# Expert blocks of 256 rows with a feature-major inner layer, interleaved with the last attention groups

## The diff under test

Each visit has 26 blocks of 256 rows (pairs) and then 18 blocks of 128 rows (singles), still 70 times 128 rows. In a pair the product with w13 has the weights as the stationary side and 256 rows as the moving side, in four chunks of 128 inner features, so the hidden layer comes out feature-major and goes straight into the down product: the two transposes back and their eviction for each 128 rows are gone. The stationary weights are read from a fixed double buffer, into which ScalarE copies the expert's high and low w13 (128x512 each) for each pair, at an address that it loads into a register. Singles keep the old form. The bank of the transposed rows and that of the down product are single instead of double. The last projections of stage A are followed at once by the first pairs, between whose steps the rest of the last attention groups is placed on all engines. The early table of blocks is taken after 11 groups instead of 12. Loops over blocks are written out instead of being hardware loops.

```diff
-UNROLL = 14
-BLOCKS = TOKENS // P + EXPERTS - 2
-EARLY_GROUPS = 12
-EARLY_TURNS = 3
-EARLY = EARLY_TURNS * UNROLL
...
+PAIR = 2 * P
+EDGE = EXPERTS - 2
+PAIRS = TOKENS // PAIR - EDGE
+SINGLES = 2 * EDGE + EDGE
+BLOCKS = PAIRS + SINGLES
+SUBS = 2 * PAIRS + SINGLES
+EARLY_GROUPS = 11
+EARLY = EARLY_GROUPS * GT * P // PAIR - EDGE
...
+def downs(j):
+    return [b for b in (j - 2, j - 1) if 0 <= b < BLOCKS and j - b == 3 - halves(b)]
...
-            def store_lower(i):
-                for u in range(UNROLL):
-                    weighed = known(pool, i * UNROLL + u + 1)
-                    constants_stand(pool)
-                    pool.wait_ge(d_yw, weighed)
+            def store_lower(lo, hi):
+                for s in range(lo, hi):
+                    pool.wait_ge(d_yw, s + 1)
...
-            with pool.Fori(0, VISIT_TURNS) as i:
-                store_lower(i)
+            inverse_std(GROUPS - 3)
+            scatter(GROUPS - 3)
+            inverse_std(GROUPS - 2)
+            store_lower(0, 4)
+            inverse_std(GROUPS - 1)
+            store_lower(4, 10)
+            scatter(GROUPS - 2)
+            scatter(GROUPS - 1)
+            store_lower(10, SUBS)
...
+            def silu(v, j):
+                p = j % 2
+                if j < PAIRS:
+                    act.wait_ge(d_g, v * PAIRS + j + 1)
+                else:
+                    act.wait_ge(d_h, v * BLOCKS + j + 1)
+                wide = halves(j) * INNER
+                nc.scalar.activation(silu_g[:, p, 0:wide], B[GATE_BANKS[p]][:, 0:wide], ACT.Silu).then_inc(d_silu, 1)
...
+            def weights_in(v, j):
+                e = nc.values_load_multi_w_load_instructions(
+                    blk_expert_i[0:1, v, j:j + 1], (mybir.EngineType.Activation,), min_val=0, max_val=EXPERTS - 1,
+                    skip_runtime_bounds_check_because="the table holds a count of experts, at most the last")[1][0]
+                nc.scalar.activation(now_hi[:, j % 2, :], w13_hi[:, bass.ds(e, 1), :].rearrange("p a i -> p (a i)"), ACT.Copy)
+                nc.scalar.activation(now_lo[:, j % 2, :], w13_lo[:, bass.ds(e, 1), :].rearrange("p a i -> p (a i)"),
+                                     ACT.Copy).then_inc(ac_w, 1)
+            def step(v, j):
+                silu(v, j)
+                if j + LEAD < BLOCKS:
+                    round_x(v, j + LEAD)
+                if j + LEAD < PAIRS:
+                    weights_in(v, j + LEAD)
+                if j - 1 >= PAIRS:
+                    hidden_out(v, j - 1)
...
+            weights_in(0, 0)
+            round_x(0, 1)
+            exp_gaps(GROUPS - 3)
+            weights_in(0, 1)
+            silu(0, 0)
+            rows_out(GROUPS - 3)
+            round_x(0, 2)
+            weights_in(0, 2)
+            step(0, 1)
...
+            for j in range(5, BLOCKS):
+                step(0, j)
...
+            for j in range(BLOCKS):
+                step(1, j)
+                while slots[finished] <= j:
+                    finish_sub(finished)
...
+            def gate_up(v, j):
+                p, J = j % 2, v * BLOCKS + j
+                dve.wait_ge(d_silu, J + 1)
+                if j < PAIRS:
+                    dve.wait_ge(d_h, J + 1)
+                    nc.vector.tensor_tensor(hidden[:, p, :], silu_g[:, p, :], B[UP_BANKS[p]][:, :], ALU.mult).then_inc(d_mul, 1)
...
+            variance(d - 2)
+            xT_copy(0, 0)
+            residual(c - 1)
+            shift_and_gaps(d - 2, gap8_norm[:, :, :])
+            mask_kv(GROUPS - 1)
+            xT_copy(0, 1)
+            largest(c - 1)
+            choose(c - 1)
+            dve.wait_ge(ac_exp8, d - 1)
+            weights_of(d - 2, exp8[:, :, :])
+            payload(d - 2)
+            gate_up(0, 0)
+            attend(GROUPS - 1)
+            xT_copy(0, 2)
+            variance(d - 1)
+            gate_up(0, 1)
+            take_places(c - 1)
+            xT_copy(0, 3)
+            weigh_lower(0)
+            pick_slots(c - 1)
...
+            for j in range(6, BLOCKS + LEAD):
+                lower_step(j, True)
...
-                parts = [(blk_xT_hi, w13_hi), (blk_xT_hi, w13_lo), (blk_xT_lo, w13_hi)]
-                for n, (rows, weights) in enumerate(parts):
-                    mm = nc.tensor.matmul(B[u % 2][:, :], rows[:, u % 2, :],
-                                          weights[:, bass.ds(e, 1), :].rearrange("p a i -> p (a i)"),
-                                          start=(n == 0), stop=(n == 2))
...
+                if j < PAIRS:
+                    pe.wait_ge(ac_w, v * PAIRS + j + 1)
+                    parts = [(blk_xT_hi, now_hi), (blk_xT_lo, now_hi), (blk_xT_hi, now_lo)]
+                    for bank, signal, first_chunk in ((GATE_BANKS[p], d_g, 0), (UP_BANKS[p], d_h, 2)):
+                        for c in range(2):
+                            cols = slice((first_chunk + c) * P, (first_chunk + c + 1) * P)
+                            for n, (rows, weights) in enumerate(parts):
+                                mm = nc.tensor.matmul(B[bank][:, c * PAIR:(c + 1) * PAIR],
+                                                      weights[:, p, cols],
+                                                      rows[:, p, :], start=(n == 0), stop=(n == 2))
+                        mm.then_inc(signal, 1)
...
+                for h in range(halves(j)):
+                    for c in range(2):
+                        lhsT = hidden[:, p, c * PAIR + h * P:c * PAIR + (h + 1) * P] if j < PAIRS else hiddenT[:, p, c * P:(c + 1) * P]
+                        mm = nc.tensor.matmul(B[Y_BANK][:, h * P:(h + 1) * P], lhsT,
+                                              w2_s[:, bass.ds(e, 1), c, :].rearrange("p a d -> p (a d)"),
+                                              start=(c == 0), stop=(c == 1))
...
+            def step(v, j):
+                up(v, j, experts[v, j])
+                if j + LEAD < BLOCKS:
+                    xT_blk(v, j + LEAD)
+                    expert_of(v, j + LEAD)
+                if j - 1 >= PAIRS:
+                    hidT(v, j - 1)
+                for b in downs(j):
+                    down(v, b, experts.pop((v, b)))
...
+            xT_blk(0, 0)
+            keys_back(GROUPS - 1)
+            output_rows(GROUPS - 2)
+            xT_blk(0, 1)
+            key_values(GROUPS - 1, (GROUPS - 1) % 2)
+            pe.wait_ge(table_ready, 1)
+            for j in range(LEAD):
+                expert_of(0, j)
+            pe.wait_ge(ac_fq, GROUPS)
+            pe.wait_ge(ac_fk, GROUPS)
+            pe.wait_ge(w13_l, 2 * EXPERTS)
+            up(0, 0, experts[0, 0])
+            last_attention(GROUPS - 1)
+            xT_blk(0, 2)
+            expert_of(0, 2)
+            pe.wait_ge(ac_attT, GROUPS - 1)
+            up(0, 1, experts[0, 1])
+            xT_blk(0, 3)
+            expert_of(0, 3)
+            last_attention_back(GROUPS - 1)
+            places(GROUPS - 2)
             pe.wait_ge(w2_in, 16)
-            visit(0, first_experts)
+            down(0, 0, experts.pop((0, 0)))
+            output_rows(GROUPS - 1)
+            step(0, 2)
+            step(0, 3)
+            places(GROUPS - 1)
+            for j in range(4, BLOCKS):
+                step(0, j)
```

More of the change, by code:

```diff
@@ L319, in known, with norm_start, norm_steps @@
             return value if isinstance(value, int) else eng.compute_val(value)
+        def norm_start(k):
+            last = block_of(NORM_ENDS[k] - 1)
+            step = next(j for j in range(BLOCKS + 2) if last in downs(j))
+            return step * GAPS + GAPS - 1
         def norm_pace(k):
[L326 to L332, removed]
+            return 2 if k in QUICK else 1
+        def norm_steps(gap):
             for k in range(len(NORM_SIZES)):
-                at = (tick - norm_tick(k)) * norm_pace(k)
+                at = (gap - norm_start(k)) * norm_pace(k)
                 for step in range(max(at, 0), min(at + norm_pace(k), NORM_STEPS)):
@@ L405, in _, with row_numbers @@
             load_groups(5, GROUPS)
[L407 to L411, removed]
+            def row_numbers(v, lo, count):
+                return nc.values_load_multi_w_load_instructions(
+                    blk_row[0:1, v, lo:lo + count], (mybir.EngineType.SP,), min_val=0, max_val=LOWER_ROWS - PAIR,
@@ L446, in _, with load_block @@
-            sp.wait_ge(ac_rows, EARLY_GROUPS + 2)
-            sp.wait_ge(table_ready, 1)
[L448 to L451, removed]
+            def load_block(v, j, row):
+                s, n = sub(j), halves(j)
+                u = s % RING
+                if v == 0 and s >= RING:
+                    for h in range(n):
+                        sp.wait_ge(blk_stored[u + h], 16 * (s // RING))
+                if v == 1 and s < RING:
+                    for h in range(n):
+                        sp.wait_ge(blk_stored[u + h], 16 * (SUBS // RING))
+                if v == 1 and s >= RING:
+                    sp.wait_ge(d_yw, SUBS + s + n - RING)
```

(147 more changed lines are left out.)

1150 lines of the change are left out of this document (612 added, 538 removed).

## The program it belongs to

```python
x = _layernorm(x + attention(x))                  # x: 32 x 256 x 128
# experts
logits = jnp.einsum('bsh,eh->bse', x, router_w)
weights, indices = jax.lax.top_k(jax.nn.softmax(logits), 2)
weights = weights / (weights.sum(axis=-1, keepdims=True) + 1e-06)
gate, up = jnp.split(jnp.einsum('bsh,ehi->bsei', x, w13), 2, axis=-1)   # w13: 8 x 128 x 512
h = jax.nn.silu(gate) * up
y = jnp.einsum('bsei,eih->bseh', h, w2)                                 # w2: 8 x 256 x 128
x = _layernorm(x + sum over the two chosen experts of weight * y)
```

## The kernel as it stood

| | |
|---|---|
| median of 3 executions | 441.24 us (440.66 to 442.99) |
| profiled execution, its own time | 441.31 us |
| span of its profile | 439.6 us |
| busy: TensorE, VectorE, ScalarE, GpSimd | 381.8, 329.0, 281.9, 230.3 us |
| chain that ended last | TensorE 53%, VectorE 23%, ScalarE 6%, GpSimd 6% |
| GpSimd stores of the first visit (70) | 959 ns each; 37.3 us idle before them, of which 29.2 us wait for nothing that the profile shows |
| GpSimd stores of the output (70) | 979 ns each; 54.0 us idle before them, of which 39.2 us wait for ScalarE |

### One profiled run, no edit

How to read it: one execution, slowest core, us unless ns; L and a number is a source line. 1 busy time by engine, 2 the same in 40 slices (tenths; PEclk the granted TensorE clock), 3 DMA queues, 4 the chain that set the end, 5 groups by cost and what they waited for, 6 DMA issues and landing times.

```text
span 439.6 us, 10676 instructions
## 1 busy us (share of the span) xinstructions
PE 381.8 (87%) x2520; PEld 323.2 (74%) x2520; DVE 329.0 (75%) x1690; ACT 281.9 (64%) x777; POOL 230.3 (52%) x246
## 2 busy tenths in 40 slices
PE   3899999999999989646999999999699999999900
PEld 3678777777888867525888888887488888888800
DVE  3548989999999899854768656565289898999950
ACT  3587877888888877225555555554257777778730
POOL 5000555554555545554666666576105566767772
PEclk9999999999999999855999999999699999999975
DMA  7396211111112200051476544452734444444110
GB/s 276 135 358 168 67 51 48 51 49 51 49 51 52 81 29 27 32 118 37 141 195 170 153 131 139 118 150 91 206 80 117 129 124 132 129 132 130 46 54 7
DMA packets 40805, 47.29 MB, mean 108 GB/s; under 512 B 6499, under 2 KB 36070, under 8 KB 40496
## 3 DMA queue, kind: packets, MB, share of 16 engines
q1 hardware_dynamic: 33104, 28.80, 25.5%
q0 software_dynamic: 7648, 17.85, 11.4%
HBM read 26.18 MB, written 20.84 MB: 107 GB/s over the span
## 4 chain that ended last, share of the span: by engine, by line
PE 53%; DVE 23%; ACT 6%; issue 6%; POOL 6%; SPq 3%; DMA 2%; POOLq 0%; DVEq 0%
PE bank L1181 20%; PE bank L1333 12%; PE bank L1324 6%; PE bank L1172 3%; PE bank L1155 3%; DVE attn L835 3%; POOL rstd L523 2%; PE bank L1294 2%; DVE idx L804 2%; DVE zrec L832 2%; DVE k_sq_lo L821 2%; POOL out L551 2%; SPq L463 2%; DVE resid L748 1%; DVE stats L722 1%
## 5 line engine op out<-in xcount | busy, mean ns | idle before, releaser
L512 POOL DMA_INDIRECT lower_rows<-rows_now x64 | 70.1, 1095 | 68.8 <-ACT rows_now L595 49.0
L641 ACT ACTIVATE silu_g<-bank 128x256 f32<-128x256 f32 x140 | 53.7, 384 | 71.2 <-PE bank L1181 71.2
L551 POOL DMA_INDIRECT out<-w_s,to_token x70 | 68.5, 979 | 54.0 <-ACT w_s L654 39.2
L1026 DVE TENSOR_TENSOR hidden<-silu_g,bank 128x256 f32<-128x256 f32 x140 | 58.9, 421 | 48.9 <-ACT silu_g L641 45.2
L1333 PE MATMUL bank<-w_s,hiddenT 128*128 x560 | 86.4, 277 | 0.8 <-DVE w_s L1041 0.8
L539 POOL DMA_INDIRECT upper_rows<-blk_in x70 | 67.1, 959 | 37.3 <-issue 29.2
L1333 PEld LDWEIGHTS bank<-w_s,hiddenT 128*128 128x128 f32 x560 | 73.9, 192 | 1.4 <-issue 1.2
L1181 PE MATMUL bank<-w_hi,blk_xT_hi 128*128 x140 | 68.6, 490 | 0.9 <-DVE blk_xT_lo L710 0.7
L1324 PE MATMUL bank<-ident,hidden 128*128 128x128 f32 x280 | 54.4, 276 | 8.4 <-DVE hidden L1026 8.4
L1181 PE MATMUL bank<-w_hi,blk_xT_lo 128*128 x140 | 56.7, 405 | 0.0
L1181 PE MATMUL bank<-w_lo,blk_xT_hi 128*128 x140 | 56.5, 403 | 0.0
(11 more groups left out here) (202 smaller groups left out, 861.6 us busy)
## 6 DMA issues: line engine op xcount, KB each, us to landing
blk_in<-upper_rows SPq DMA_DIRECT2D x70, 130.0 KB, 2.3
blk_in<-lower_rows SPq DMA_DIRECT2D x70, 66.0 KB, 2.2
x_in<-in_x SPq DMA_DIRECT2D x16, 256.0 KB
x_all<-in_x SPq DMA_DIRECT2D x16, 256.0 KB, 5.5
w_s<-in_w SPq DMA_DIRECT2D x1, 2048.0 KB, 9.6
upper_rows<-fill_upper SPq DMA_DIRECT2D x13, 130.0 KB, 4.3
upper_rows<-blk_in POOLq DMA_INDIRECT x70, 3.0
out<-w_s,to_token POOLq DMA_INDIRECT x70, 2.3
```

Source lines behind the costliest of these rows:

```text
L512: pool.indirect_dma_start(out=lower_rows[:, :], out_offset=bass.IndirectOffsetOnAxis(ap=rows_now[:, 1 - par, t, SLOT_NOW:SLOT_NOW + 1].bit ...
L551: pool.indirect_dma_start(out=out_rows_v[:, :], out_offset=bass.IndirectOffsetOnAxis(ap=to_token[:, b:b + 1], axis=0), in_=out_rows[:, b % ...
L641: nc.scalar.activation(silu_g[:, u % 2, :], B[u % 2][:, 0:INNER], ACT.Silu).then_inc(d_silu, 1)
L1026: nc.vector.tensor_tensor(hidden[:, u % 2, :], silu_g[:, u % 2, :], B[u % 2][:, INNER:2 * INNER], ALU.mult).then_inc(d_mul, 1)
```

## A guess before measuring

It took TensorE to bound the first visit and ScalarE to become the limit in the second. From 441 us it took 9 (first visit), 2 (second visit) and 6 (drain), giving 424 us, 80% range 411 to 441.

## On the chip

New time over old: 0.9665, so faster.

The changed kernel takes 427.2 us (median; 426.08 to 428.47) against 442.1 us for the kernel before on the same chip: a ratio of 0.9665, 95% interval 0.9618 to 0.9713. The profiled execution took 428.47 us and spans 426.7 us, 12.9 us less than the span of before.

The account below looks back on a forecast made before the run.

Parts of the forecast that it names:

- The pair on TensorE: First visit: a pair needs about 2.6 us of TensorE against 2.92 for two blocks, four transposes back (0.44) being dropped.
- The first visit's 9 us: First visit, bounded by TensorE: 0.35 us less for each of 26 pairs, about 9 us gained.
- The second visit's 2 us: Second visit: ScalarE becomes the limit near the old pace, 3.3 us a pair against 3.1 before; 2 us of gain taken.
- 3.3 us of durations a pair: ScalarE, second visit: silu 0.63, rounding 0.39, two weight copies 1.26 and two finishes at 0.50.
- the rival of 451 us: ScalarE's copies hold each pair at 3.6 us in the second visit, 3.0 in the first; chance of slower 0.18.
- The drain's 6 us: Drain of stage A, TensorE 6.5 us busy of 15: pairs fill part, VectorE's last-group work remains; 6 us gained.
- GpSimd does not undo it: First visit: GpSimd's 959 ns stores, with half a microsecond of unexplained idle each, sit in a hardware loop that goes.

## Review

### Why the prediction's total came close and its terms did not

**The main cause of the measured gain.** The kernel went from 442.1 to 427.2 us, and the largest term of that is that a pair costs less than two blocks. Most of the gain does not need the interleaving: with the attention groups run to their end first, everything else of the change kept, the kernel took 430.3 us against 440.8 before (ratio 0.9768, interval 0.9738 to 0.9798), and interleaving adds about 1.0%. By the trace of that kernel the pairs of the first visit take 71.9 us instead of 78.4 and those of the second 69.5 instead of 76.9, 13.8 us together; the singles give 9.1 of that back, and the switch between the visits and the tail save 7.4. No run kept the blocks of 128 rows beside the rest of the change, so these shares are read from the traces.

**The pair on TensorE: right in mechanism and size.** The prediction said that TensorE bounds the first visit, and that a pair would take 2.6 us instead of 2.92 because four transposes back to feature-major go. The trace shows 2.55 us without a gap, and 2.55 again in the second visit when ScalarE's weight copies are left out and TensorE is busy for 60.46 of 61 us. Not every step of the first visit keeps that pace: without interleaving its 26 steps take 2.77 us on average. The twofold number of weight loads costs nothing that can be seen: the twelve products of a pair, of 256 columns each, take 1.51 us, and the six of two blocks, of 512 columns each, took 0.78 us a block, or 1.56.

**The first visit's 9 us: wrong, the singles were left out of the sum.** The prediction multiplied 26 pairs by 0.35 us and took the 18 singles at their old price. Without interleaving the first visit went from 103.3 to 101.5 us only: the pairs gave 6.5, and the singles took 4.6 back (29.5 us instead of 24.9 for 17 intervals, 1.74 us each instead of 1.47). What made them slower is a part of the change that the prediction never priced: the rows transposed for a block now have one bank of PSUM instead of two in turn. With a second bank given back, and nothing else changed, the singles of the first visit take 1.47 to 1.52 us once they run steadily, and the kernel 421.2 us, 6.0 us less than the change (interval of the ratio to before 0.9499 to 0.957 against 0.9618 to 0.9713). Of these, 3.4 us show in the singles of the first visit (26.2 instead of 29.5 us). In the trace the slow step has two gaps. The next block's transpose can only start once VectorE has read the former block's rows from that bank. Behind that transpose 0.38 us of idle time is shown as issue, and there a load of the same block's expert number stands in TensorE's program. That this load, held back by the wait ahead of it, is what fills the second gap is read from the order of the program and was not tried by itself.

**The second visit's 2 us: near, as the remainder of larger terms.** The prediction estimated that ScalarE would be the limit there at near the old pace, for 3.3 us of durations a pair. From its first silu to its last this visit saved 2.8 us, but as the pairs' 7.3 less the singles' 4.5. The price of a copy was right (0.63 and 0.62 us), and ScalarE is nearly full: 59.84 busy of 64 us. But durations overlap at their ends, as the prediction itself said, and a pair takes 2.68 us, not 3.3. Leaving the copies out, which takes ScalarE down to 42.03 us of 61, brings a pair to 2.55 us and the kernel to 422.4. So ScalarE's load costs 0.13 us a pair, and TensorE's own 2.55 us are nearly as long as the 2.68. Hence the rival of 451 us, copies that hold each pair at 3.6 us, did not come about.

**The drain's 6 us: about 4.5 us by the medians, known to a few us only, and the step that failed was the one on GpSimd.** The first block did start 19.4 us earlier, and the granted clock from 190 to 205 us rose from 0.50 to 0.89 of full speed, that is from the 1.2 GHz level towards 2.4, as TensorE went from 6.47 to 12.84 us busy of 15. But 16.7 us of the head start were gone by the end of the first visit. Set against the same kernel without interleaving, the first five steps of the pairs, between which the rest of the attention groups now runs, take 24.1 us instead of 13.2, and the eleventh 11.8 instead of 2.5; the other twenty are 1.6 us shorter together.

The eleventh step is GpSimd's. The prediction said that "GpSimd does not undo it", since the half microsecond of unexplained idle time between its stores would go with the hardware loop. That was a misreading of the trace of before, whose stores inside that loop look like this:

```profile
212.39 0.96 POOL L539 DMA_INDIRECT upper_rows<-blk_in  x1 [0.30 <-issue]
...
218.09 0.96 POOL L539 DMA_INDIRECT upper_rows<-blk_in  x1 [0.52 <-issue]
219.56 0.96 POOL L539 DMA_INDIRECT upper_rows<-blk_in  x1 [0.51 <-issue]
```

Late stores already followed each other with 0.30 us between them inside the loop, and 0.96 and 0.51 us add up to the 1.47 us of a block, so the rest of the half microsecond fits waiting for the next block. Nor did the idle time before the 70 stores go: it is 37.7 us in after and 37.3 in before. What counts is the floor: an indirect store of 128 rows takes 0.96 us and the next one starts 0.30 us later, so two of them take 2.52 us, as much as TensorE needs for the pair. GpSimd has no slack for the eight scatters of attention rows that the interleaving puts among the stores, and the silu of the twelfth pair came 11.8 us after that of the eleventh. With the scatters spread one by one among the stores the kernel took 425.1 us (ratio 0.9647, 0.9624 to 0.967, against 0.9665), so their order is not what costs; that their number is what costs follows from the floor and was not tried with fewer. The granted clock fell in that wait, from 1.00 (219.0 to 220.7 us) to 0.50 (227.5 to 232): the eight down products behind 6.87 us of idle take 2.07 us instead of 1.06.

Two switches of ScalarE's tables, for one exponential of 0.26 us, hold silu and with it VectorE and TensorE in the fifth of those steps. Without interleaving no such switch falls between the blocks. The timeline of ScalarE, and the wait of TensorE that follows:

```profile
203.07 1.28 ACT L799 ACT_TABLE_LOAD   x1
204.36 0.26 ACT L799 ACTIVATE exp_late<-gap_late 128x64 f32<-128x64 f32 x1
204.64 1.28 ACT L749 ACT_TABLE_LOAD   x1
205.93 0.60 ACT L749 ACTIVATE silu_g<-bank 128x512 f32<-128x512 f32 x1
```

```profile
207.89 0.41 PE L1430 MATMUL bank<-ident,blk_in 128*128 128x128 f32 x2 [3.13 <-DVE blk_xT_lo L857]
```

The two loads take 2.56 us, and TensorE waits 3.13. The Trainium skill, "ScalarE: Activation LUTs", section "What ACT_TABLE_LOAD costs", puts a load at about 1283 ns, which the trace bears out with 1.28 us, and adds a drain of about 1380 ns to each switch. Here the second load starts 0.02 us behind the exponential and silu 0.01 us behind the load, so no drain of that size is seen, and the measurement decides.

**What was not in the sum at all.** By the two traces the drain and the first visit together gave 2.7 us, where the prediction counted 15, and the second visit from its first silu to its last 2.8, where it counted 2. The switch between the visits became 3.1 us shorter and the tail 4.2 us, 7.3 us together, for which it counted nothing. That these made up for most of what was missing, so that 424 came near 427.2 us, is luck.

In the traces the first loads of upper rows are issued from 296.6 us on instead of 308.35, and TensorE no longer waits 3.79 us for one; what lets them start earlier was not isolated. In the tail GpSimd's output stores run back to back 1.28 us apart in both kernels. Behind the last silu 13 of them are still to come in before and 9 in after, and the last comes at 418.65 instead of 431.48 us. The earlier first output store is not the reason: with the final layernorms started in larger groups it came 5.6 us later, and the kernel took 425.6 us. From the seventeenth output store to the last, 53 intervals, it is 69.6 us in after, 69.2 with the second bank, 68.5 without weight copies, and 74.8 in before. 53 times 1.28 us is 67.8, so in the changed kernel GpSimd's stores, and not the blocks, set the pace from there to the end. This fits that faster singles gained nothing there: the run with the second bank saved 1.6 us up to the last silu and lost 1.3 in the tail.

### What to carry to other kernels

When blocks get a new shape, price the ones that keep the old shape too: here the bank that they lost cost 6.0 us by the medians, of which 3.4 show in the singles of the first visit. Before filling an idle stretch with work, ask whether the engines that stand behind it have room for the sum of both streams; here a queue of indirect stores at 1.26 us each gave back 9.2 us of a head start of 19.4. Before idle time in front of an engine's instructions is counted as overhead that a rewrite removes, set it beside the pace of the work that feeds the engine: of the 0.5 us here 0.30 was a floor, and the rest went with the 1.47 us of a block.

### What the runs showed of the hardware that was not expected

- Two indirect stores of 128 rows on GpSimd's queue start no closer than 1.26 us (first visit) to 1.28 us (output), of which 0.96 to 0.98 are shown as busy.
- Products with 256 moving columns and a new stationary side each time start 0.12 us apart at the full granted clock; their weight loads, 0.19 to 0.20 us by their records, are hidden.
- A wait for a PSUM bank cost TensorE more than the wait: 0.38 us of idle time shown as issue stood behind it, and both went with the second bank. What fills the 0.38 us was not tried by itself.
